# Block-diagonal attention scores on one Trainium2 core: heads 0 to 7 as two 64-row products on the two halves of the array

## The chip, the cores and the metric

The kernel runs on one core of one Trainium2 chip. The metric is the device time of one execution in microseconds (us). The kernel before took 1685.03 us as the median of three runs (1681.7 to 1687.27). All data are float32. The products run on TensorE (in the profile PE for the matmuls and PEld for the weight loads), the rest on VectorE (DVE), ScalarE (ACT) and GpSimd (POOL); SyncE (SP) issues most DMAs. For TensorE the profile gives a granted clock: 1.0 stands for 2.4 GHz, 0.5 for 1.2 GHz.

## The reference, cut to what matters

A batch of 16 images with 16 patch tokens each and 512 text tokens each is embedded to 528 tokens of 192 features. An attention block with 12 heads of 16 features and 64 landmarks follows, and then a soft mixture of 64 experts. The change is in the attention's first product, `sim1`: for each head, the 528 queries against the 64 landmark keys.

```python
sim1 = jnp.einsum('bhnd,bhmd->bhnm', q, k_landmarks)
attn1 = jax.nn.softmax(sim1, axis=-1)
attn2_inv = moore_penrose_iter_pinv(attn2, PINV_ITERS)
out = attn1 @ (attn2_inv @ (attn3 @ v))
out = out.transpose(0, 2, 1, 3).reshape(B, N, C)
out = out @ w_proj.T + b_proj
```

## The kernel before, in words

The program is a row of stages: setup, `landmarks`, `pseudo_inverse`, `attention`, `experts`, `combine`. The change is in `attention`, a loop with one turn for each image. Each engine has its program written out by hand in order, and semaphores tie the engines together.

A turn of TensorE (`turn`) puts together three pieces of work for three images: the front of image i+1 (`scores`, `probs`, `out`, `out_img`), the tail of image i (`tail0` projects the attention's output, `tail1` turns the normed rows, `tail2` makes the router's logits), and the router of image i-1 (`tail3` to `tail5`). The order is: scores 0, scores 1, part of tail0, scores 2, the rest of tail0, probs 0, scores 3, tail3, probs 1, scores 4, probs 2, tail4, probs 3, probs 4, tail5, out, out_img, tail1, tail2. Before the first turn stands a front of image 0 alone; turn 0 has no router work; fourteen turns (1 to 14) have all three pieces; two short turns at the end have no front.

The 528 tokens are cut into five chunks: chunk 0 is the 16 patch tokens, chunks 1 to 4 have 128 text tokens each. For each chunk `scores` (lines 1400 to 1415) makes two products. Their stationary operand is the chunk's queries `qb`: 128 rows (8 heads of 16 features) by 16 or 128 columns. Their moving operand is `kl`, 12 heads by 64 landmarks: GpSimd (`keys`) spreads the landmark keys over it with a mask, so that the columns of head h are zero outside that head's 16 rows. The first product (line 1413) has 512 columns, heads 0 to 7. The second (line 1414) has 256 columns, heads 8 to 11, out of the second group of 128 rows. The result, 768 columns, begins at the start of a pair of PSUM banks: `S0` (banks 0 and 1) for chunks 0, 2 and 4, `S1` (banks 2 and 3) for chunks 1 and 3. `out_img` later writes 64 columns at the start of bank 0.

A float32 product is two passes on TensorE. Each pass is a record of its own in the trace, a LDWEIGHTS and a MATMUL; so 80 products of a line are x160.

For each chunk DVE (`front`) reads the 768 columns twice: a maximum for each head (line 1700) and the subtraction of it (line 1701). ACT takes the exponential (line 1589). TensorE transposes it (`probs`, line 1423), and ACT copies the transposed rows out (line 1584, `p1T`). DVE's order in a turn is: the router's maximum, front 0, front 1, part of tail0, front 2, the rest of tail0, front 3, front 4, the statistics of the layer norm (lines 1744 to 1750), the router's softmax (lines 1771 to 1775), the norm. ACT's lines 1622 (`eC`) and 1584 (`xs`) then feed TensorE's `tail5` (lines 1511 to 1514), behind which stand the products of `out` (line 1438) and all the rest of the turn.

The queries of image b+1 and its `kl` are loaded and made after scores 4 of image b, so the semaphore of scores 4 also releases SP and POOL.

Of the kernel before, what the change touches and what calls it, by code (L numbers as in the profile page):

```python
# [19 lines left out]
M = 64  # L20
# [3 lines left out]
NH, D = 12, H // 12  # L24
# [149 lines left out]
def build(nc, t):  # L174
    with ExitStack() as ctx:
# [63 lines left out]
        with ExitStack() as work:  # L239
            attention(nc, c, t, lambda n, s, d=F32: sb("at_" + n, s, d, work), sem)  # L240
# [1032 lines left out]
def attention(nc, c, t, sb, sem):  # L1273

    qb = sb("qb", [P, 2, N])
# [23 lines left out]
    F_ = Slots(sem, "at", AT_FRONT)  # L1299
# [4 lines left out]
    def two(product):  # L1304

        b0 = banks[F_.at[product][0]]
        return ps[:, b0:b0 + 2, :].rearrange("p k n -> p (k n)")

    def one(product):
        return ps[:, banks[R_.at[product][0]], :]  # L1310

# [13 lines left out]
    with nc.Block() as block:  # L1325
# [75 lines left out]
        def _(te):  # L1401
            def scores(k, b):
                c0, n = chunks[k]
                if k == 1:
                    te.wait_ge(F_.free("outB"), ONE + b)
                if k == 0:
                    te.wait_ge(q_in, b * 16 + 16)
                    te.wait_ge(kl_in, b + 1)
                    te.wait_ge(F_.free("out_img"), ONE + b)
                te.wait_ge(shifted, ONE + b * TILES + max(k - 1, 0))  # L1410
                out = two(f"scores{k}")
                klf = kl[:].rearrange("p h m -> p (h m)")
                nc.tensor.matmul(out[0:n, 0:512], qb[:, 0, c0:c0 + n], klf[:, 0:512], start=True, stop=True)  # L1413
                nc.tensor.matmul(out[0:n, 512:768], qb[:, 1, c0:c0 + n], klf[:, 512:768], start=True, stop=True  # L1414
                                 ).then_inc(F_.full(f"scores{k}"), 1)

            def probs(k, b):
                c0, n = chunks[k]
# [33 lines left out]
            def tail0(b, part):  # L1452

                for product in ("outA", "out_img", "outB"):
                    F_.wait_free(te, product, b)
                for k in ((4, 0, 1), (2, 3))[part]:
                    n, c0 = tiles[k]
                    product = "proj0" if k == 4 else f"proj{1 + k // 2}"
                    lo = H * (k % 2) if k < 4 else 0
                    if k in (4, 0, 2):  # L1460
                        R_.claim(te, product, b)
                    nc.tensor.matmul(one(product)[0:n, lo:lo + H], oA[:, c0:c0 + n], c.wprojT[:, 0, :], start=True, stop=False)
                    last = nc.tensor.matmul(one(product)[0:n, lo:lo + H], oB[:, c0:c0 + n], c.wprojT[0:M + 1, 1, :],
                                            start=False, stop=True)
                    if k in (4, 1, 3):
                        last.then_inc(R_.full(product), 1)

            def tail1(b):
                te.wait_ge(xn_in, b + 1)
                for k, (n, c0) in enumerate(tiles):  # L1470
                    R_.claim(te, f"xnT{k}", b)
                    for e in range(2):
                        last = nc.tensor.transpose(one(f"xnT{k}")[0:K2, P * e:P * e + P], xn[:, k, K2 * e:K2 * e + K2], c.ident)
                    last.then_inc(R_.full(f"xnT{k}"), 1)
# [49 lines left out]
            def turn(i, front=True, tail=True, router=True):  # L1524

                if front:
                    scores(0, i + 1)
                    scores(1, i + 1)
# [4 lines left out]
                if front:  # L1533
                    scores(2, i + 1)
# [153 lines left out]
        def _(ve):  # L1688
# [5 lines left out]
            def front(k, b):  # L1694

                c0, n = chunks[k]
                F_.wait_full(ve, f"scores{k}", b)
                src = two(f"scores{k}")[0:n, 0:NH * M].rearrange("p (h m) -> p h m", m=M)
                ve.wait_ge(shifted, ONE + b * TILES + max(k - 1, 0))
                ch.link(nc.vector.tensor_reduce(neg[0:n, k % 2, :], src, AX.X, ALU.max, negate=True))  # L1700
                nc.vector.tensor_tensor(e1[0:n, k, :].rearrange("p (h m) -> p h m", m=M), src,  # L1701
                                        neg[0:n, k % 2, :].unsqueeze(2).to_broadcast([n, NH, M]), ALU.add).then_inc(shifted, 1)
# [93 lines left out]
            def turn(i, front_=True, tail=True, router=True):  # L1796
# [3 lines left out]
                if front_:  # L1800
                    front(0, i + 1)
                    front(1, i + 1)
                if tail:
                    tail0(i, 0)
                if front_:
                    front(2, i + 1)
# [270 lines left out]
```

## Time and profile before

| | |
|---|---|
| median of 3 runs | 1685.03 us (1681.7 to 1687.27) |
| the profiled execution | 1686.15 us, its span 1684.5 us |
| TensorE (PE) busy in the span | 1366.5 us, 81% |
| VectorE (DVE) busy | 1033.7 us, 61% |
| ScalarE (ACT) busy | 723.5 us, 43% |
| mean granted clock | 0.884 |

A row of the timeline gives the start in us, the time to the end of the last instruction, the engine, the line, the operation, the tiles (out<-in), the shape as rows*columns of the stationary operand and rows x columns of the moving one, a count, and in brackets the idle time of the engine just before and what ended it. A row of busy time by stretch gives the stretch, its length, the busy time (and number of instructions) of PE, PEld, DVE, ACT and POOL in that order, the granted clock, the share of the DMA engines' time and GB/s. Matmuls are pipelined: the record of one is longer than the time until the next one may start.

### The profile page before, as it was taken

The page shows a single profiled execution, that of the slowest core. Times are in us where ns is not written, and L with a number is a line of the kernel's source. Part 1 is how long each engine was busy: PE and PEld are TensorE (multiplying, and loading weights), DVE is VectorE, ACT ScalarE, POOL GpSimd, SP SyncE. Part 2 cuts the span into 40 slices and gives each one's busy share as a digit, 9 for nine tenths or more (in the row PEclk, how much of TensorE's full clock was granted, in tenths as well). Part 3 has the DMA queues.
Part 4 walks back from the last instruction along what each step waited for, and adds up shares of the span by engine and source line. Part 5 has one row for each costly group of instructions (what it writes and reads, how often), then busy time and mean ns, then how long its engine had stood idle before and what let it go on. Part 6 is the DMA issues. An engine that isn't in the chain of part 4 may idle for free. (4 is left out here: it accounts for less than half of the span.)

```text
span 1684.5 us, 37466 instructions
## 1 busy us (share of the span) xinstructions
PE 1366.5 (81%) x13448; PEld 930.1 (55%) x13448; DVE 1033.7 (61%) x2866; ACT 723.5 (43%) x1518; POOL 471.9 (28%) x561
## 2 busy tenths in 40 slices
PE   5037988899888998899987988989889867767668
PEld 3025666666666666899974544545545432323245
DVE  4846888878888864666655776767767740101034
ACT  2124666556656644444534455554554531101100
POOL 3366566656665600222001110100111000000013
PEclk9558999989999979999988999999999978989865
DMA  5012122222222200000003000000100008898833
GB/s 105 21 45 76 55 78 72 64 61 68 74 70 63 70 20 23 17 22 22 23 15 143 17 29 19 29 19 16 29 19 16 16 7 355 320 372 331 328 94 135
DMA packets 45271, 141.35 MB, mean 84 GB/s; under 512 B 9013, under 2 KB 20890, under 8 KB 40986
## 3 DMA queue, kind: packets, MB, share of 16 engines
q1 hardware_dynamic: 29426, 108.29, 17.6%
q0 software_dynamic: 14592, 31.67, 6.9%
q8 instruction: 62, 1.02, 0.2%
q10 hardware_dynamic: 1176, 0.25, 0.1%
q14 instruction: 15, 0.12, 0.0%
HBM read 118.89 MB, written 21.28 MB: 83 GB/s over the span
## 5 line engine op out<-in xcount | busy, mean ns | idle before, releaser
L690 PE MATMUL psum<-lm_k,lm_ql 128*128 128x64 f32 (+1 forms) x384 | 122.2, 449 | 12.4 <-ACT lm_p L875 12.2
L669 PE MATMUL psum<-lm_hnT,late_room 96*128 96x288 f32 (+1 forms) x384 | 116.7, 453 | 13.9 <-ACT lm_hnT L794 13.9
L1922 PE MATMUL psum<-ex_w,ex_xg 64*32 64x512 f32 (+1 forms) x768 | 87.8, 597 | 46.6 <-DMA ex_w<-in_L_ffn_w 41.6
L1961 DVE COPY ex_hT<-psum 128x768 f32<-128x768 f32 x16 | 15.3, 958 | 162.5 <-PE psum L1932 162.5
L690 PEld LDWEIGHTS psum<-lm_k,lm_ql 128*128 128x128 f32 x384 | 68.3, 200 | 67.5 <-issue 54.7
L1700 DVE TENSOR_REDUCE at_neg<-psum 128x12 f32<-128x768 f32 (+1 forms) x80 | 76.0, 951 | 39.1 <-PE psum L1414 33.9
L875 ACT ACTIVATE lm_p<-psum,lm_small 128x576 f32<-128x576 f32 x96 | 70.4, 734 | 67.0 <-DVE lm_small L992 67.0
L669 PEld LDWEIGHTS psum<-lm_hnT,late_room 96*128 96x128 f32 x384 | 77.5, 212 | 35.1 <-ACT lm_hnT L794 17.6
L1954 ACT ACTIVATE ex_hs<-psum 128x768 f32<-128x768 f32 x16 | 13.0, 811 | 185.8 <-PE psum L1922 185.8
L1589 ACT ACTIVATE at_e<-at_e 128x768 f32<-128x768 f32 (+1 forms) x80 | 67.0, 837 | 58.5 <-DVE at_e L1701 57.4
L1413 PE MATMUL psum<-at_kl,at_qb 128*128 128x512 f32 (+1 forms) x160 | 84.9, 612 | 6.2 <-DMA at_qb<-q_rows 5.0
L1423 PE MATMUL psum<-const,at_e 128*128 128x128 f32 x480 | 69.2, 281 | 23.0 <-ACT at_p1T L1584 19.2
L1193 PE MATMUL psum<-pi_r,pi_q 64*64 64x80 f32 (+1 forms) x2304 | 83.9, 226 | 4.7 <-DVE pi_r L1245 4.6
L1584 ACT ACTIVATE at_p1T<-psum 128x256 f32<-128x256 f32 (+3 forms) x160 | 60.2, 427 | 58.4 <-PE psum L1423 58.1
L1212 ACT ACTIVATE pi_q<-psum 128x480 f32<-128x480 f32 x96 | 54.7, 570 | 68.0 <-PE psum L1186 68.0
L1193 PEld LDWEIGHTS psum<-pi_r,pi_q 64*64 64x64 f32 x2304 | 80.0, 133 | 6.6 <-DVE pi_r L1245 6.6
L1922 PEld LDWEIGHTS psum<-ex_w,ex_xg 64*32 64x32 f32 x768 | 25.0, 120 | 100.3 <-issue 48.9
L996 DVE COPY lm_p3T<-psum 128x512 f32<-128x512 f32 x96 | 65.9, 686 | 23.2 <-PE psum L707 23.2
L992 DVE TENSOR_REDUCE lm_small<-psum 128x1 f32<-128x576 f32 x96 | 71.0, 751 | 12.7 <-PE psum L690 12.7
L1701 DVE TENSOR_TENSOR at_e<-psum,at_neg 128x768 f32<-128x768 f32 (+1 forms) x80 | 76.4, 955 | 2.8
L1380 POOL COPY h<-at_hw 128x768 f32 (+1 forms) x16 | 13.2, 826 | 220.9 <-DVE at_hw L1730 220.9
L1423 PEld LDWEIGHTS psum<-const,at_e 128*128 128x128 f32 x480 | 53.8, 142 | 38.5 <-ACT at_p1T L1584 25.9
(289 smaller groups left out, 3382.9 us busy)
## 6 DMA issues: line engine op xcount, KB each, us to landing
ex_w<-in_L_ffn_w SPq DMA_DIRECT2D x32, 2304.0 KB, 12.6
q_rows<-lm_q SPq DMA_DIRECT2D x16, 528.0 KB
at_qb<-q_rows SPq DMA_DIRECT2D x16, 528.0 KB, 3.5
out<-h POOLq DMA_DIRECT2D x16, 384.0 KB, 2.9
attn_rows<-lm_x SPq DMA_DIRECT2D x16, 192.0 KB
pi_x_in<-attn_rows SPq DMA_DIRECT2D x16, 192.0 KB, 2.7
router_rows<-at_CT SPq DMA_DIRECT2D x16, 132.0 KB, 2.3
co_CT<-router_rows SPq DMA_DIRECT2D x16, 132.0 KB, 2.5
```

The source lines that it names most:

```text
L669: last = nc.tensor.matmul(ps[:, bank(product), 0:width], c.wT[:, e, lo:lo + P], hnT[:, e, c0:c0 + width], start=(e == 0), stop=(e == 1))
L690: last = nc.tensor.matmul(ps[:, bank(f"sim3_{p}") + c0 // 512, 0:n], ql[:, 2 * p:2 * p + 2, :], src[:, c0:c0 + n], start=True, stop=True)
L875: nc.scalar.activation(p3[:, p % 3, :], src, ACT.Exp, bias=small[:, 3, p:p + 1], accum_out=small[:, 4, p:p + 1]).then_inc(exp3, 1)
L992: nc.vector.tensor_reduce(small[:, 3, p:p + 1], src, AX.X, ALU.max, negate=True).then_inc(max3, 1)
L996: nc.vector.tensor_copy(p3T[:, 0:TT, p, :], ps[:, bank(f"p3T_{p}"), :].rearrange("p (k m) -> p k m", m=HW)).then_inc(S.free(f"p3T_{p}"), 1)
L1193: last = nc.tensor.matmul(bb[s][at, p, lo:EV], q[at, s, p, 0:M], r[at, s, p, lo:EV], start=True, stop=True)
L1413: nc.tensor.matmul(out[0:n, 0:512], qb[:, 0, c0:c0 + n], klf[:, 0:512], start=True, stop=True)
L1423: last = nc.tensor.transpose(out[:, P * p:P * p + P], e1[:, k, HW * p:HW * p + HW], c.ident)
L1589: nc.scalar.activation(e1[0:n, k, :], e1[0:n, k, :], ACT.Exp).then_inc(exp_in, 1)
L1700: ch.link(nc.vector.tensor_reduce(neg[0:n, k % 2, :], src, AX.X, ALU.max, negate=True))
L1701: nc.vector.tensor_tensor(e1[0:n, k, :].rearrange("p (h m) -> p h m", m=M), src, neg[0:n, k % 2, :].unsqueeze(2).to_broadcast([n, NH, M]), ...
L1922: last = nc.tensor.matmul(hid[u][R32 * j:R32 * j + R32, c0:c0 + n], x, w, start=(k == 0), stop=(k == 3))
```

## The change

`scores` makes the product of heads 8 to 11 first. Then it makes heads 0 to 7 as two products in place of one: rows 0 to 63 with columns 0 to 255 of `kl` (heads 0 to 3), and rows 64 to 127 with columns 256 to 511 (heads 4 to 7). The left-out quarters of the old product are zeros of the mask. The 768 result columns now lie at the end of the pair of banks, so that heads 0 to 3 are in the first bank (columns 256 to 511 of it) and heads 4 to 7 in the second (columns 0 to 255 of it), with heads 8 to 11 behind them. The semaphore is raised by the last half. DVE reads the moved columns.

```diff
+    def score_columns(k):
+
+        return two(f"scores{k}")[:, 1024 - NH * M:1024]
...
-                out = two(f"scores{k}")
+                out = score_columns(k)
                 klf = kl[:].rearrange("p h m -> p (h m)")
-                nc.tensor.matmul(out[0:n, 0:512], qb[:, 0, c0:c0 + n], klf[:, 0:512], start=True, stop=True)
-                nc.tensor.matmul(out[0:n, 512:768], qb[:, 1, c0:c0 + n], klf[:, 512:768], start=True, stop=True
-                                 ).then_inc(F_.full(f"scores{k}"), 1)
+                nc.tensor.matmul(out[0:n, 512:768], qb[:, 1, c0:c0 + n], klf[:, 512:768], start=True, stop=True)
+                for half in range(2):
+                    rows = slice(M * half, M * half + M)
+                    cols = slice(256 * half, 256 * half + 256)
+                    last = nc.tensor.matmul(out[0:n, cols], qb[rows, 0, c0:c0 + n], klf[rows, cols], start=True, stop=True)
+                last.then_inc(F_.full(f"scores{k}"), 1)
...
-                src = two(f"scores{k}")[0:n, 0:NH * M].rearrange("p (h m) -> p h m", m=M)
+                src = score_columns(k)[0:n].rearrange("p (h m) -> p h m", m=M)
```

## Rows read from the trace of the kernel before

**Rows 1.** Page: the costliest groups (line, shapes, count | busy, mean ns | idle before).

```profile
L1700 DVE TENSOR_REDUCE at_neg<-psum 128x12 f32<-128x768 f32 (+1 forms) x80 | 76.0, 951 | 39.1 <-PE psum L1414 33.9
L1922 PE MATMUL psum<-ex_w,ex_xg 64*32 64x512 f32 (+1 forms) x768 | 87.8, 597 | 46.6 <-DMA ex_w<-in_L_ffn_w 41.6
```

**Rows 2.** Busy time by stretch: the dense part of one turn.

```profile
1048.67:1064.33 15.66, 15.41 (x78) 10.15 (x78) 12.64 (x20) 7.92 (x17) 3.17 (x4) 1.00 0.10 35
```

**Rows 3.** Timeline of TensorE: the first product of turns 2 and 14.

```profile
956.54 1.03 PE L1413 MATMUL psum<-at_kl,at_qb 128*16 128x512 f32 x2
...
1325.16 0.60 PE L1413 MATMUL psum<-at_kl,at_qb 128*16 128x512 f32 x1
```

**Rows 4.** Timeline: what the third, fourth and fifth chunk and the router's branch wait for.

```profile
1055.30 0.96 DVE L1700 TENSOR_REDUCE at_neg<-psum 128x12 f32<-128x768 f32 x1 [0.53 <-PE psum L1414]
1058.56 0.96 DVE L1700 TENSOR_REDUCE at_neg<-psum 128x12 f32<-128x768 f32 x1 [0.84 <-PE psum L1414]
1061.05 0.96 DVE L1700 TENSOR_REDUCE at_neg<-psum 128x12 f32<-128x768 f32 x1 [0.54 <-PE psum L1414]
1066.56 0.42 ACT L1622 ACTIVATE at_eC<-at_eC 128x256 f32<-128x256 f32 x1 [0.89 <-DVE at_eC L1775]
1067.97 0.87 PE L1511 MATMUL psum<-const,at_xs 128*128 128x128 f32 x3 [1.37 <-ACT at_xs L1584]
```

**Rows 5.** Timeline of TensorE: chunk 2, and chunks 0 and 1 with their neighbours.

```profile
1053.72 1.02 PE L1413 MATMUL psum<-at_kl,at_qb 128*128 128x512 f32 x2
1054.58 0.59 PE L1414 MATMUL psum<-at_kl,at_qb 128*128 128x256 f32 x2
1055.01 0.49 PE L1462 MATMUL psum<-wprojT,at_oA 128*128 128x192 f32 x2
...
1079.39 1.03 PE L1413 MATMUL psum<-at_kl,at_qb 128*16 128x512 f32 x2
1080.26 0.59 PE L1414 MATMUL psum<-at_kl,at_qb 128*16 128x256 f32 x2
1080.78 1.12 PE L1413 MATMUL psum<-at_kl,at_qb 128*128 128x512 f32 x2
1081.74 0.59 PE L1414 MATMUL psum<-at_kl,at_qb 128*128 128x256 f32 x2
1082.27 0.50 PE L1462 MATMUL psum<-wprojT,at_oA 128*16 128x192 f32 x2
```

**Rows 6.** Timeline of TensorE: a change from 128 rows to 64.

```profile
187.48 0.27 PE L707 MATMUL psum<-const,lm_p 128*128 128x128 f32 x1
187.68 0.27 PE L723 MATMUL psum<-lm_x2T 64*64 64x64 f32 x2
```

**Rows 7.** Timeline of TensorE: products on separate parts of the array.

```profile
1072.26 1.02 PE L1438 MATMUL psum<-at_p1T,at_zb 128*32 128x512 f32 x4
1073.12 1.02 PE L1438 MATMUL psum<-at_p1T,const 128*32 128x512 f32 x4
...
749.81 0.58 PE L1193 MATMUL psum<-pi_r,pi_q 64*64 64x80 f32 x12
```

**Rows 8.** Busy time by stretch, round the falls of the clock.

```profile
897.07:944.86 47.79, 39.95 (x251) 24.56 (x247) 35.38 (x92) 23.72 (x49) 7.35 (x12) 1.00 0.11 38
944.86:948.27 3.41, 3.12 (x16) 1.56 (x20) 2.78 (x15) 1.84 (x5) 0.00 (x0) 0.50 0.00 0
1064.33:1067.74 3.41, 1.30 (x10) 0.83 (x8) 2.74 (x18) 2.01 (x5) 0.00 (x0) 1.00 0.00 0
1067.74:1071.15 3.41, 3.18 (x16) 1.56 (x20) 2.72 (x15) 1.87 (x4) 0.00 (x0) 0.50 0.00 0
1344.22:1347.63 3.41, 3.14 (x16) 1.56 (x20) 2.73 (x15) 1.83 (x4) 0.00 (x0) 0.50 0.00 0
```

**Rows 9.** Timeline: the front of image 0.

```profile
873.23 1.89 PE L1413 MATMUL psum<-at_kl,at_qb 128*16 128x512 f32 x2 [5.03 <-DMA at_qb<-q_rows]
876.06 0.95 DVE L1700 TENSOR_REDUCE at_neg<-psum 16x12 f32<-16x768 f32 x1 [4.88 <-issue]
```

## The prediction

> **What bounds the kernel now.** I read the costliest groups first, then the busy time by stretch, then the timeline of one turn of the attention stage, then the waits on its chain.
>
> The stages follow each other, so what attention loses or gains moves all that is behind it. The experts, next in line, wait for their weights' DMA [rows 1], and those loads need room that attention gives free at its end; they start earlier or later with it. So the whole price of the change is read from the attention stage.
>
> Inside it one turn repeats. Turn 2 starts at 956.54 and turn 14 at 1325.16 [rows 3], 30.72 us a turn. In the first 15.66 us of a turn TensorE is busy for 15.41 [rows 2]: there it is the bound. DVE waits for it ahead of the third, fourth and fifth chunk, 0.53, 0.84 and 0.54 us [rows 4], always for line 1414, the last score product. After the fifth chunk the chain leaves TensorE: DVE finishes its statistics and the router's subtraction without a long wait, ACT waits 0.89 us for that (line 1622), and TensorE waits 1.37 us for ACT ahead of line 1511 [rows 4]. From line 1511 on TensorE's order holds the turn again. So the chain of a turn is: the score products up to the fifth chunk, DVE, ACT, line 1511, TensorE. A fifth chunk that is ready earlier brings the end of the turn forward, as long as DVE can follow: its three waits sum to 1.91 us, which is the room.
>
> **The change, step by step.** I take prices at the full clock. A 512-column product, two passes, holds TensorE for 1054.58 - 1053.72 = 0.86 us, a 256-column one for 1055.01 - 1054.58 = 0.43 [rows 5], one pass for 0.21. The last pass is done 0.38 us after it starts (0.59 less 0.21).
>
> *Removed:* one product of 0.86 a chunk. *Added:* two of 256 columns on different rows. If they run side by side they cost 0.43 together, so 0.43 a chunk is won. No row of before has two products on different rows and the same columns. The nearest show independent parts side by side: two products of line 1438 on different column strips pass 512 columns twice in 1073.12 - 1072.26 = 0.86, the time of one alone, and twelve passes of 80 columns on diagonal quarters (64 rows by 64) are done in 0.58 [rows 7], where one after the other they would need 12 x 0.067 = 0.80 and the last one's latency. So the ends are 0.43 and 0.86, and I take 0.43, since the second pattern already splits the rows.
>
> *A new change of shape.* Where the shape of the used array changes, the next product starts late. From 16 columns to 128, 1080.26 to 1080.78 is 0.52 in place of 0.43; from 128 to 16, 1081.74 to 1082.27 is 0.53 [rows 5]: 0.10 us. From 128 rows to 64, 0.20 passes between starts [rows 6], where 128 columns in one pass need 0.11: again 0.10. And behind a change the first weights are not loaded under the product before: 1080.78 to 1081.74 is 0.96 in place of 0.86, so 0.10 for 128 columns; with 16 columns 1079.39 to 1080.26 is 0.87, so 0.01 [rows 5]. A change costs 0.20 us, with 16 columns 0.11. Its lower end is nothing, if rows split with no drain; its upper end is 0.10 more, if the two halves' weights load one after the other.
>
> *Sum to the fifth chunk.* Chunk 0 gets one new change, into the halves (the one behind it is there already): 0.43 - 0.11 = 0.32. Chunk 1 too: 0.43 - 0.20 = 0.23. Chunks 2, 3 and 4 get two changes, in and out: for the stream 0.43 - 0.40 = 0.03 each. But the way out comes behind the semaphore: scores 2 is ready 1.45 us after its start now (1054.58 + 0.59 - 1053.72) and 0.43 + 0.10 + 0.10 + 0.21 + 0.38 = 1.22 after, 0.23 earlier. So the fifth chunk is ready 0.32 + 0.23 + 0.03 + 0.03 + 0.23 = 0.84 us earlier. With changes at nothing it would be 5 x 0.43 = 2.15; with halves' weights in series 0.84 - 4 x 0.10 = 0.44; with no overlap 0.84 - 5 x 0.43 = -1.31.
>
> The Trainium skill says under "TensorEngine Tiling (Array Packing)", Theoretical Speedup, that a dimension of at most 64 gives up to twice the speed; by that alone a turn would win 2.15 us and the kernel 34, and the rows on changes of shape are why I stay below it.
>
> *What costs nothing.* DVE's reads are the same 768 columns, across the same two banks. TensorE gets six passes and six weight loads a chunk in place of four; twelve in 0.58 us [rows 7] show that it issues them faster than that. No queue gets a new wait: SP and POOL still go by scores 4, which comes earlier. What is late next: of DVE's three waits I expect the first to shrink to about 0.1 (its chunk is ready 0.78 earlier, DVE itself only 0.32), and the other two to stay near 0.8 and 0.5.
>
> Fifteen turns have tail and front: 15 x 0.84 = 12.6. In the front of image 0, at half clock, DVE waits for chunk 0 [rows 9]; twice 0.32 is 0.65. Together 13.3 us.
>
> **The clock.** In each of turns 1 to 14 the granted clock falls to 0.5 for 3.41 us; the first fall is at 944.86, the last at 1344.22 [rows 8], 30.72 apart: turns and falls keep step. In the stretch before a fall TensorE was busy 1.30 us of 3.41, in the low stretch 3.18 [rows 8], with lines 1511 to 1438, at 1.2 GHz. At 2.4 GHz that work needs half, so a low stretch costs about 1.5 us. The stretch from 897.07 to 944.86, over a turn long, has no fall [rows 8].
>
> A turn that wants 0.84 less can stay in step only if its low stretch costs 0.84 more. But 3.41 at half speed costs 1.7 at the most, 0.2 above now. So I expect turn and fall to drift apart, and some turns to go without one. How many no row says. With all of them low the sum is 1685.0 - 13.3 = 1671.7; with none it is 14 x 1.5 = 21 less, 1650.7. I take 0.4 of the turns without, since the thin stretch stays in every turn: 8.4 less, **1663 us**. The profiled execution, 1686.15 (span 1684.5), would come to about 1664.5; the median stands 1.1 below it.
>
> **The rivals.**
> 1. *Forecast, with some turns at full clock:* 1651 to 1672, taken as 1663. Chance 0.56.
> 2. *All turns keep a low stretch:* 1671.7. For it: the thin stretch is unchanged. Against it: the drift. 0.10.
> 3. *In step:* turns stay at 30.72 and the low stretch takes the gain back. For it: twelve turns kept step within hundredths. Against it: the 0.2 us of room. Only image 0's front and turn 0 gain, 0.65 + 0.84: 1683.5. 0.12.
> 4. *Halves overlap in part.* Both write the same 128 partitions of PSUM, which no row of before shows at once. If the pair takes 0.60 in place of 0.43, 5 x 0.17 eats the 0.84: 1685. 0.06. The Trainium skill, "TensorE: Matmul & The Clock Gate", Part 3, measured 3.07 for four row tiles; as an estimate, the same share for two is 1.53, a pair of 0.56, 0.19 a turn and 1682; no run here shows it yet.
> 5. *Halves one after the other (slower).* The change then does not do what its words say: TensorE gets 0.40 more on each of chunks 2 to 4 and their semaphores are late, 1.31 a turn, 16 x 1.31 = 21: 1706, or down to 1685 where late turns lose their low stretch. It decides from a pair of 0.60 up. 0.10.
> 6. *Changes of shape cost less for rows:* up to 2.15 a turn, 16 x 2.15 = 34: 1651. Against it: the 0.10 in [rows 6]. 0.06.
>
> **How the numbers follow.** Faster by over 0.3% (5 us, about what a measurement of this kernel can tell from no change): cases 1, 2 and 6, 0.72. Within 0.3%: 3 and 4, 0.18. Slower: 5, 0.10. The predicted time is case 1's, 1663. The range, 1651 to 1684, holds cases 1, 2, 3 and 6, and with them the upper end of 0.44 a turn (weights in series, 1678 with every turn low); left out are 4 and 5, 0.16, and what noise takes off at the ends.
>
> **What would show it.** Right: the halves' first passes start within 0.02 us of each other, and both passes of both hold TensorE for about 0.53 with the exposed load; 0.31 between the last pass of heads 8 to 11 and the first of the halves; DVE's wait ahead of the third chunk near 0.1; turns of mixed length, near 28.4 without a low stretch and near 30 with one; fewer than 14 falls of the clock, or falls no longer 30.72 apart. Wrong: halves 0.43 apart; a second change of weights exposed; turns still 30.72 apart; the 1.37 wait ahead of line 1511 grown by what the front won.

## The result, and the profile after

The changed kernel took 1662.6 us, the median of four runs (1655.7 to 1664.17), against 1684.31 us before (1681.7 to 1687.27, four runs). The ratio is 0.9863, with a 95% interval of 0.983 to 0.9895. Single runs of the kernel before lay between 1677.66 and 1693.23 us over all the comparisons below, so turn lengths, read from the traces to 0.01 us, carry most of what follows.

The score products first. These are rows of TensorE's timeline of the changed kernel, in a turn that starts at 1013.17; line 1417 is now the product of heads 8 to 11, line 1421 the two halves. The last row asks for the moment 1014.95 to 1015.0 alone.

```profile
1013.17 0.61 PE L1417 MATMUL psum<-at_kl,at_qb 128*16 128x256 f32 x2
1013.71 0.61 PE L1421 MATMUL psum<-at_kl,at_qb 64*16 64x256 f32 x4
1014.25 0.70 PE L1417 MATMUL psum<-at_kl,at_qb 128*128 128x256 f32 x2
1014.88 0.70 PE L1421 MATMUL psum<-at_kl,at_qb 64*128 64x256 f32 x4
1015.51 0.50 PE L1469 MATMUL psum<-wprojT,at_oA 128*16 128x192 f32 x2
...
1017.67 0.59 PE L1417 MATMUL psum<-at_kl,at_qb 128*128 128x256 f32 x2
1018.20 0.70 PE L1421 MATMUL psum<-at_kl,at_qb 64*128 64x256 f32 x4
1018.83 0.59 PE L1469 MATMUL psum<-wprojT,at_oA 128*128 128x192 f32 x2
...
1014.88 0.49 PE L1421 MATMUL psum<-at_kl,at_qb 64*128 64x256 f32 x2
```

At 1014.95 two passes run at once: both had started within 0.12 us, where the two passes of one product start 0.21 apart. They are the first passes of the two halves, on the same columns of the array and the same PSUM partitions. All four passes hold TensorE for 0.63 us (1014.88 to 1015.51): 0.10 for weights that nothing hides, 2 x 0.21, and 0.10 for the next change of shape. From heads 8 to 11 into the halves it is 0.53 (1017.67 to 1018.20), again 0.10 over the 0.43 of [rows 5].

DVE's waits for the third, fourth and fifth chunk, and TensorE's wait ahead of the router's transposes (line 1518, line 1511 before), from the timeline of the same turn:

```profile
1019.04 0.96 DVE L1707 TENSOR_REDUCE at_neg<-psum 128x12 f32<-128x768 f32 x1
1022.26 0.96 DVE L1707 TENSOR_REDUCE at_neg<-psum 128x12 f32<-128x768 f32 x1 [0.81 <-PE psum L1421]
1024.68 0.96 DVE L1707 TENSOR_REDUCE at_neg<-psum 128x12 f32<-128x768 f32 x1 [0.47 <-PE psum L1421]
...
1031.60 0.73 PE L1518 MATMUL psum<-const,at_xs 128*128 128x128 f32 x3 [1.16 <-ACT at_xs L1591]
```

The fifth chunk is taken up 1024.68 - 1013.17 = 11.51 us into the turn; before, it was 1061.05 - 1048.67 = 12.38 [rows 2, 4]. It is 0.87 earlier. Against [rows 4], the first of DVE's three waits is gone and the other two are nearly what they were. TensorE's wait is 1.16 in place of 1.37, so it has not taken the front's gain back.

Now the clock. The first two rows are busy time by stretch for two whole turns of the changed kernel (columns as ahead of the prediction), the third is one of its low stretches, and the fourth a low stretch in turn 0:

```profile
984.73:1013.17 28.44, 24.87 (x170) 14.69 (x169) 21.51 (x62) 15.91 (x35) 3.67 (x6) 1.00 0.08 24
1013.17:1043.15 29.98, 26.42 (x171) 15.08 (x170) 21.51 (x62) 15.92 (x35) 3.68 (x6) 0.94 0.07 23
...
1031.77:1035.18 3.41, 3.41 (x20) 1.27 (x23) 2.40 (x13) 2.01 (x6) 0.00 (x0) 0.50 0.00 0
915.72:919.13 3.41, 3.41 (x18) 1.03 (x12) 0.50 (x3) 2.63 (x6) 0.00 (x0) 0.50 0.00 0
```

Turns are of two kinds now: 28.44 us with the clock at 1.0 throughout (28.69 in turn 1), and 29.96 to 30.09 with one low stretch of 3.41. Of turns 1 to 14, eight have a fall and six have none; before, all fourteen had one [rows 8]. Turns 1 to 13 take 29.31 us on average, 1.42 less than the 30.74 of before.

The 22.0 us between the two profiled spans (1684.47 and 1662.49) come from these places. Turns 1 to 14, from the first product of turn 1 to the first projection of the short turns behind them, give 430.86 - 411.52 = 19.3. These are the ends of that stretch, the kernel before first:

```profile
925.60 0.60 PE L1413 MATMUL psum<-at_kl,at_qb 128*16 128x512 f32 x1
1356.46 0.32 PE L1462 MATMUL psum<-wprojT,at_oA 128*16 128x192 f32 x1 [0.50 <-ACT at_rT L1584]
...
925.95 0.39 PE L1417 MATMUL psum<-at_kl,at_qb 128*16 128x256 f32 x1
1337.47 0.48 PE L1469 MATMUL psum<-wprojT,at_oA 128*16 128x192 f32 x2 [0.50 <-ACT at_rT L1591]
```

The front of image 0 and turn 0 together are 1.05 *longer* (a fall of the clock came into turn 0). The experts and what follows are 3.0 shorter, and the stages before attention 0.7. The change touches neither, and I count both as variation: over all the traces of this study, the part behind attention takes 324.5 to 328.0 us, whatever the turns were, and attention starts at 868.2 to 883.0.

### The profile page after: what moved, and what is told of

The parts are those of the page before. It is cut to its first block and busy times, and to the rows that moved or that the text cites. A ratio compares the mean times of both kernels' runs of the same rounds, so it can differ in the third digit from the quotient of the medians.

```text
span 1662.5 us, 37786 instructions
## 1 busy us (share of the span) xinstructions
PE 1344.5 (81%) x13608; PEld 918.9 (55%) x13608; DVE 1033.1 (62%) x2866; ACT 722.9 (43%) x1518; POOL 470.9 (28%) x561
## 5 line engine op out<-in xcount | busy, mean ns | idle before, releaser
L669 PE MATMUL psum<-lm_hnT,late_room 96*128 96x288 f32 (+1 forms) x384 | 120.1, 464 | 13.9 <-ACT lm_hnT L794 13.9
L1186 PE MATMUL psum<-pi_ev 64*64 64x80 f32 x1920 | 69.7, 229 | 0.0
```

What stands on the lines that cost most here:

```text
L669: last = nc.tensor.matmul(ps[:, bank(product), 0:width], c.wT[:, e, lo:lo + P], hnT[:, e, c0:c0 + width], start=(e == 0), stop=(e == 1))
L1186: last = nc.tensor.matmul(a[s][at, p, :], x[at, s, p, 0:M], x[at, s, p, :], start=True, stop=True)
```

## The experiments

Each has its expectation as it stood on record. "Turn at full clock" means a turn whose granted clock is 1.0 throughout.

**1. New order and new columns, but no halves.**

```diff
-                    last = nc.tensor.matmul(out[0:n, cols], qb[rows, 0, c0:c0 + n], klf[rows, cols], start=True, stop=True)
+                    last = nc.tensor.matmul(out[0:n, cols], qb[:, 0, c0:c0 + n], klf[:, cols], start=True, stop=True)
```

> The new order and the new columns are kept, but both halves are products of all 128 rows by 256 columns, so nothing runs side by side and no shape changes. Theory A (the gain is side-by-side work less the changes of shape, and turns keep step with the falls of the clock where a turn would want about 29.2 us at full clock): a chunk holds TensorE for 3 x 0.43 = 1.29 us as before, turns 30.7 us apart, 14 falls of the clock, 1684 us (1679 to 1689). Rival R1 (order and place of the columns in the banks bring part of the gain): turns below 30.5, under 1678 us.

Measured: 1686.81 us (ten runs), ratio to before 1.001 (0.9982 to 1.0038). Every turn has its fall. Order and place of the columns bring nothing that can be seen; R1 is out. The starts of turns 1 and 2 and of the last two of the loop, from the timeline:

```profile
936.63 0.39 PE L1417 MATMUL psum<-at_kl,at_qb 128*16 128x256 f32 x1
...
967.83 0.39 PE L1417 MATMUL psum<-at_kl,at_qb 128*16 128x256 f32 x1
...
1306.36 0.39 PE L1417 MATMUL psum<-at_kl,at_qb 128*16 128x256 f32 x1
...
1337.10 0.39 PE L1417 MATMUL psum<-at_kl,at_qb 128*16 128x256 f32 x1
```

The first of these turns takes 31.20 us, the last 30.74. Between them the lengths are 30.87, 30.87, 30.85, 30.81, 30.76 and then 30.72 to 30.75. This kernel's turns come into step with the falls, which lie 30.72 apart throughout.

**2. Both halves on rows 0 to 63.**

```diff
-                    last = nc.tensor.matmul(out[0:n, cols], qb[rows, 0, c0:c0 + n], klf[rows, cols], start=True, stop=True)
+                    last = nc.tensor.matmul(out[0:n, cols], qb[0:M, 0, c0:c0 + n], klf[0:M, 0:256], start=True, stop=True)
```

> Both halves use rows 0 to 63 (heads 4 to 7 get the scores of heads 0 to 3), so they queue behind each other on one half of the array, with all changes of shape kept. Theory A: the halves' first passes lie 0.43 us apart in place of 0.01, the fifth chunk is ready 5 x 0.43 = 2.15 us later than in the changed kernel, a turn at full clock wants 28.4 + 2.15 = 30.6; turns come out at 30.6 to 30.9 with few falls of the clock or none, 1680 to 1690 us. Rival R2 (the clock plays no part, time is the sum of the path): 1662.6 + 16 x 2.15 = 1697 us, and 14 falls. Rival R3 (halves cost the same on one half as on two): 1663 us.

Measured: 1703.35 us, ratio 1.0116 (1.0066 to 1.0167): slower than before. Two products of its timeline and a wait ahead of line 1518 in a turn without a fall; then a turn at full clock, the stretches of two falls, and the low part of the front of image 0:

```profile
1001.67 1.13 PE L1421 MATMUL psum<-at_kl,at_qb 64*128 64x256 f32 x4
1002.73 0.50 PE L1469 MATMUL psum<-wprojT,at_oA 128*16 128x192 f32 x2
...
1111.78 0.30 PE L1518 MATMUL psum<-const,at_xs 128*128 128x128 f32 x1 [1.56 <-ACT at_xs L1591]
```

```profile
1091.24:1121.78 30.54, 27.00 (x171) 16.35 (x170) 21.55 (x62) 16.04 (x35) 3.67 (x6) 1.00 0.07 22
1141.61:1148.44 6.83, 6.12 (x26) 2.13 (x28) 3.14 (x17) 4.67 (x10) 0.00 (x0) 0.50 0.08 20
1175.74:1179.15 3.41, 3.41 (x16) 1.53 (x20) 2.53 (x14) 1.87 (x5) 0.00 (x0) 0.50 0.00 0
870.27:902.68 32.41, 27.97 (x82) 14.49 (x84) 9.55 (x10) 8.16 (x16) 3.62 (x5) 0.50 0.42 163
```

The halves now take 1.06 us (1001.67 to 1002.73) in place of 0.63: exactly the 0.43 that side-by-side work wins. R3 is out. A turn at full clock is 30.54, as forecast (30.6). The time was not as forecast. Of turns 1 to 14, eight had no fall and took 30.54 to 30.60, as Theory A had it. In the other six stood three falls of 6.83 us, each with one of 3.41 in the turn behind it, and made those turns about 33.4 and 32.1 long. The front of image 0 ran at half clock for nearly all of its length and took 34.48 us, against 26.15 in the kernel before. Against the profiled execution of the kernel before, turns 1 to 14 lost 10.9 us, and the front and turn 0 lost another 11.2. Theory A was right on the products and wrong on what the clock does with a longer path.

**3 and 4. The thin stretch filled, in the kernel before and in the changed one.** The thin stretch is the one ahead of the router's transposes, where TensorE waits for ACT. To fill it, the fifth chunk's transposes are made twice, over the same values.

```diff
-                for p in range(PAIRS):
+                for p in list(range(PAIRS)) * (2 if k == TT else 1):
```

> The kernel before, with the six transposes of the fifth chunk's probabilities made twice (the second time over the same values), in the thin stretch ahead of line 1511 where TensorE waits 1.37 us. Theory A (the fall of the clock follows the thin stretch and costs 1.5 us a turn): the falls vanish in most turns, turns come out at 29.2 to 29.4 us in place of 30.72, 14 x 1.4 = 20 us less, 1664 us (1659 to 1672). Rival R2 (low stretches cost nothing on the path): 1684 us, or 14 x 0.65 = 9 more.

> The changed kernel with the same six transposes made twice. Theory A: all turns like its turns without a fall, 28.4 to 28.6 us in place of a mean of 29.3, 14 x 0.8 = 11 us less than 1662.6: 1651 us (1647 to 1656). Rival R2: 1663 us or more.

Measured: 1668.24 us, ratio to before 0.9894 (0.9843 to 0.9944), for the kernel before with the fill; 1650.84 us, ratio 0.9804 (0.9759 to 0.985), for the changed kernel with it. R2 is out. Busy time from 925 us to the end of turn 14, and the starts of turns 2 and 14, of the kernel before with the fill:

```profile
925.00:1340.00 415.00, 373.16 (x2327) 224.59 (x2326) 303.65 (x874) 225.27 (x479) 49.06 (x80) 1.00 0.07 22
```

```profile
958.17 0.60 PE L1413 MATMUL psum<-at_kl,at_qb 128*16 128x512 f32 x1
...
1309.79 0.60 PE L1413 MATMUL psum<-at_kl,at_qb 128*16 128x512 f32 x1
```

And the same of the changed kernel with the fill:

```profile
925.00:1320.00 395.00, 353.50 (x2431) 212.67 (x2429) 297.83 (x865) 221.30 (x474) 49.00 (x80) 1.00 0.08 23
```

```profile
949.04 0.39 PE L1417 MATMUL psum<-at_kl,at_qb 128*16 128x256 f32 x1
...
1290.27 0.39 PE L1417 MATMUL psum<-at_kl,at_qb 128*16 128x256 f32 x1
```

None of turns 1 to 14 has a fall any more: more work for TensorE, a faster kernel. Turns are 351.62 / 12 = 29.30 us before and 341.23 / 12 = 28.44 after. With the clock out of the way the change is worth 0.86 us a turn. The rest of its 1.42 is falls that it does without.

**5 and 6. The kernel before, with the fifth chunk's 512-column product made twice, and three times.**

```diff
-                nc.tensor.matmul(out[0:n, 0:512], qb[:, 0, c0:c0 + n], klf[:, 0:512], start=True, stop=True)
+                for _ in range(2 if k == TT else 1):
+                    nc.tensor.matmul(out[0:n, 0:512], qb[:, 0, c0:c0 + n], klf[:, 0:512], start=True, stop=True)
```

(3 in place of 2 in the second.)

> The kernel before, with the fifth chunk's 512-column product made twice: 0.86 us more of TensorE work a turn, on the path. Theory A (turns keep step with the falls of the clock): at full clock a turn wants 29.30 (as measured with the doubled transposes) + 0.86 = 30.16; the mean turn stays at 30.7, with falls in fewer of the turns than 14, and the time stays at 1685 (1680 to 1692). Rival R2 (time is the sum of the path): 30.72 + 0.86 = 31.58 a turn, 1685 + 15 x 0.86 = 1698 us.

> The same product made three times: 1.72 us more a turn. Theory A: a turn at full clock wants 31.02; turns at 31.0 with few falls, 1685 + 15 x 0.3 = 1690 us (1686 to 1698; more if falls come in pairs, as they did once in seven turns with both halves on the same rows). Rival R2: 32.44 a turn, 1685 + 15 x 1.72 = 1711 us.

Measured: 1707.24 us, ratio 1.0129 (1.0096 to 1.0162), and 1726.03 us, ratio 1.0224 (1.0187 to 1.0262). Both theories miss, and on the same side. Three turn starts of the first, its wait ahead of the router's transposes in the turn before these and in the first of them, and the falls of the same two turns:

```profile
1149.14 0.60 PE L1414 MATMUL psum<-at_kl,at_qb 128*16 128x512 f32 x1
...
1182.27 0.60 PE L1414 MATMUL psum<-at_kl,at_qb 128*16 128x512 f32 x1
...
1214.00 0.60 PE L1414 MATMUL psum<-at_kl,at_qb 128*16 128x512 f32 x1
...
1137.57 0.30 PE L1512 MATMUL psum<-const,at_xs 128*128 128x128 f32 x1 [1.84 <-ACT at_xs L1585]
1169.33 0.87 PE L1512 MATMUL psum<-const,at_xs 128*128 128x128 f32 x3 [1.87 <-ACT at_xs L1585]
```

```profile
1138.03:1141.44 3.41, 3.41 (x18) 1.24 (x21) 2.15 (x11) 2.23 (x6) 0.00 (x0) 0.50 0.00 0
1168.75:1175.57 6.82, 6.24 (x28) 2.15 (x30) 2.98 (x16) 4.63 (x10) 0.00 (x0) 0.50 0.08 20
```

Turns of 33.13 and 31.73 us alternate. The full-clock turn would be 29.30 + 0.86 = 30.16, so the one kind pays 3.0 us for a fall of 6.83 and the other 1.6 for one of 3.41. The extra product holds back DVE and ACT, so TensorE's wait ahead of line 1512 grows from 1.37 [rows 4] to 1.87: the thin stretch becomes longer. But it does so in every turn, 1.84 in the turn of the short fall and 1.87 in that of the long one, so why every second fall is twice as long is not shown. Turns do not take an addition up into a shorter low stretch. 0.86 on the path cost 1.65 us a turn (mean 32.39 against 30.74), as 0.86 off the path won 1.42.

**7 and 8. Three 64-row products a chunk, without and with the fill.** Heads 8 to 11 have only 64 rows that count, so in chunks 1 to 4 they too can go on one half.

```diff
-        return two(f"scores{k}")[:, 1024 - NH * M:1024]
+        return two(f"scores{k}")[:, 0:NH * M]
...
-                nc.tensor.matmul(out[0:n, 512:768], qb[:, 1, c0:c0 + n], klf[:, 512:768], start=True, stop=True)
-                for half in range(2):
-                    rows = slice(M * half, M * half + M)
-                    cols = slice(256 * half, 256 * half + 256)
-                    last = nc.tensor.matmul(out[0:n, cols], qb[rows, 0, c0:c0 + n], klf[rows, cols], start=True, stop=True)
+                parts = ((0, 0, 0, 0), (512, 1, 0, 256), (256, 0, 1, 512))
+                for col, half, group, src in (parts if k else parts[2:] + parts[:2]):
+                    rows = slice(M * half, M * half + M) if k or not group else slice(0, P)
+                    last = nc.tensor.matmul(out[0:n, col:col + 256], qb[rows, group, c0:c0 + n], klf[rows, src:src + 256],
+                                            start=True, stop=True)
...
+                at = (0, 1, 4, 5, 2, 3)
...
-                    last = nc.tensor.transpose(out[:, P * p:P * p + P], e1[:, k, HW * p:HW * p + HW], c.ident)
+                    last = nc.tensor.transpose(out[:, P * p:P * p + P], e1[:, k, HW * at[p]:HW * at[p] + HW], c.ident)
```

> The changed kernel, with heads 8 to 11 too as a product of 64 rows on the first half in chunks 1 to 4 (their other 64 rows of the mask are zeros), last in order, so that a chunk is three 64-row products; the columns are kept as heads 0 to 3, 8 to 11, 4 to 7, so that each half of the array has a bank to itself. Theory A (a change of shape costs 0.20): chunk 1 loses one change, the other chunks keep their number and their time (0.10 + 0.10 + 0.86 + 0.20 as now), so a turn at full clock wants 28.43 - 0.20 = 28.23; with falls in half of the turns 1658 us (1652 to 1663). Rival R4 (the second product on the first half delays the semaphore, since nothing runs beside it): up to 0.2 a turn slower than the changed kernel, 1666 us.

> The same with the fifth chunk's transposes made twice. Theory A: all turns without a fall at 28.23, 1650.8 - 15 x 0.2 = 1648 us. Rival R4: 1651 or more.

Measured: 1661.53 us, ratio 0.9853 (0.9819 to 0.9886), and 1650.22 us, ratio 0.9784 (0.9747 to 0.9821). The starts of turns 2 and 14 of the filled kernel, and the low part of its front of image 0:

```profile
956.92 0.39 PE L1420 MATMUL psum<-at_kl,at_qb 128*16 128x256 f32 x1
...
1295.24 0.39 PE L1420 MATMUL psum<-at_kl,at_qb 128*16 128x256 f32 x1
```

```profile
871.39:894.05 22.66, 18.86 (x66) 11.93 (x66) 9.55 (x10) 6.98 (x14) 3.62 (x5) 0.50 0.37 140
```

Turns at full clock are 338.32 / 12 = 28.19 us, where 28.23 was expected (without the fill they alternate with 29.73). So the change of shape saved is worth 0.25, near the 0.20 expected, and R4 is out. But by the total neither can be told from its sister with two halves. In the profiled executions the front of image 0 is where the gain went: it ran at half clock for its first 22.66 us, and with turn 0 it took 57.05, against 52.14 in experiment 4. That this holds for the medians too is not shown, since the profiled execution of experiment 4 was its fastest (1645.43).

**9 and 10. Halves on chunks 0 and 1 alone, and on chunks 2 to 4 alone, both with the fill.**

```diff
-                    rows = slice(M * half, M * half + M)
+                    rows = slice(M * half, M * half + M) if k in (0, 1) else slice(0, P)
```

((2, 3, 4) in the second.)

> Halves on chunks 0 and 1 alone (in chunks 2 to 4 the two products of heads 0 to 7 have all 128 rows), with the fifth chunk's transposes made twice, so that no turn has a fall and turns can be compared to 0.01 us. Theory A (a change of shape costs 0.20, with 16 columns 0.11, and those behind chunks 0 and 1 were there already): a turn is 0.32 + 0.23 = 0.55 shorter than 29.30, 28.75. Rival R5 (the gain is the same for each chunk, 0.87 / 5): 28.95.

> Halves on chunks 2, 3 and 4 alone, with the same doubled transposes. Theory A: 0.03 + 0.03 + 0.23 = 0.29 shorter, 29.01, nearly all of it because the way out of the fifth chunk's change comes behind its semaphore. Rival R5: 29.30 - 3 x 0.17 = 28.78.

Measured: 1659.2 and 1663.54 us, one time each. The starts of turns 2 and 14, in the first and in the second:

```profile
956.30 0.39 PE L1417 MATMUL psum<-at_kl,at_qb 128*16 128x256 f32 x1
...
1301.53 0.39 PE L1417 MATMUL psum<-at_kl,at_qb 128*16 128x256 f32 x1
```

```profile
958.35 0.39 PE L1417 MATMUL psum<-at_kl,at_qb 128*16 128x256 f32 x1
...
1306.28 0.39 PE L1417 MATMUL psum<-at_kl,at_qb 128*16 128x256 f32 x1
```

345.23 / 12 = 28.77 and 347.93 / 12 = 28.99. Against 29.30 that is 0.53 for chunks 0 and 1 (0.55 expected) and 0.31 for chunks 2 to 4 (0.29 expected), together 0.84 where all five gave 0.86. R5 is out: two chunks bring nearly two thirds, because one of their two changes of shape was there already.

**11. As 8, with the transposes of all chunks doubled in the front of image 0.**

```diff
-                for p in list(range(PAIRS)) * (2 if k == TT else 1):
+                for p in list(range(PAIRS)) * (2 if k == TT or (isinstance(b, int) and b == 0) else 1):
```

> The three 64-row products with the doubled transposes, which in the front of image 0 are doubled for all five chunks. Theory A: the low stretch of 27 us in that front ends earlier and its first turn falls from 28.2 to about 25, 1650 - 3 = 1647 us. Rival R6 (DVE holds that front and the clock there is idle cost): 1650 us.

Measured: 1647.79 us (1647.02 to 1648.54), ratio to before 0.9782 (0.974 to 0.9823). The front and turn 0, by stretch, to be set against the row of experiment 8:

```profile
870.91:879.68 8.77, 8.68 (x30) 5.02 (x30) 5.72 (x6) 0.84 (x1) 0.00 (x0) 0.50 0.00 1
879.68:924.08 44.40, 33.93 (x262) 21.45 (x261) 23.78 (x59) 21.32 (x43) 7.84 (x13) 1.00 0.36 136
```

The low part falls from 22.66 to 8.77 us, and front and turn 0 together from 57.05 to 53.17. The front alone went to 27.12, not to 25; turn 0 won the rest. But that the doubled transposes did this is not shown. The front of experiment 4, where only the fifth chunk's transposes are doubled, left half clock just as early, after 8.70 us, and took 24.55:

```profile
868.20:876.90 8.70, 8.70 (x26) 3.95 (x26) 5.72 (x6) 1.42 (x4) 0.00 (x0) 0.50 0.00 1
```

How long that front stays at half clock differs that much from trace to trace, so one trace of each cannot decide between Theory A and R6. This is the lowest median of the study, but its interval does not part it from experiments 4 and 8.

## Why the prediction was right

**The products.** Right term by term. Side by side, 0.43 a chunk: shown by the two passes at 1014.95 and by experiment 2, which loses just that. Of the two ends, 0.43 and 0.86, the lower was right, and PSUM took both halves' writes to the same partitions, in two banks, at full rate (0.21 us for each pair of passes, as for one). The Trainium skill's 3.07 for four row tiles ("TensorE: Matmul & The Clock Gate", Part 3) would have made the pair 0.56 as an estimate; the page gives no number for two tiles, and here they took 0.43.

**The changes of shape.** Right: 0.10 for the late start and 0.10 for the open weights, in the rows after, and the turn of experiments 7 and 8 is 0.25 shorter for the one change that it does without. The bound of weights loaded in series did not come true. The Trainium skill's "up to 2x" ("TensorEngine Tiling (Array Packing)", Theoretical Speedup) holds for the pair, 0.86 to 0.43. The 2.15 a turn that the prediction worked out from it was two and a half times too high.

**The sum to the fifth chunk.** 0.84 forecast, 0.86 by experiments 3 and 4, split 0.53 and 0.31 as worked out. The sum over front and turn 0 (0.65 + 0.84) failed: the front went only from 26.15 to 26.08, and turn 0 from 26.22 to 27.34, since the clock fell in it, where it had not before.

**The clock.** The step that a turn cannot hold its old length was right: turns of 28.44 and 29.98 stand where 28.4 and near 30 were forecast. The share of 0.4 of turns without a fall was an estimate with no row behind it; that 6 of 14 is 0.43 is luck. Turns 1 to 14 won 19.3 us, forecast 11.8 + 8.4 = 20.2. That the total met 1663 within a microsecond is partly luck: the loss in turn 0 was made good by 3.7 us in stages that the change does not touch.

**The rivals.** All turns low, and in step, fell with the two kinds of turns. Partial overlap, and cheaper changes of shape, fell with the rows. Halves in series did not happen, and experiment 2 prices it: 1703 us. That this is near the 1706 of the plain sum is luck, since turns 1 to 14 lost 10.9 of the 14 x 1.31 = 18.3 us and a low front of image 0 brought much of the rest. The milder end that I gave it, 1685, where late turns would do without their falls, came half true: eight of the fourteen turns did without. But in experiments 2, 5 and 6 a longer path also brought longer falls.

**What stays open.** What decides in which turns the clock falls, and for how long. That the falls of turns 1 to 14 hang on the thin stretch is shown by experiments 3 and 4, where filling it removed them all. The length of TensorE's wait in it does not decide by itself: in turns 2 to 14 it is 1.56 to 1.60 us in experiment 2, with a fall in five of them, and 1.37 to 1.42 in the kernel before, with a fall in each. Why the changed kernel's falls come 30.72 or 58.03 us apart is open too.

## What to carry to other kernels

Count changes of array shape before splitting a product: here each half-array pair won 0.43 us and each new change cost 0.20, so two of the five chunks brought most of the gain. Put the split where a change of shape stands already, and the way out of it behind the semaphore that others wait for. And look for a thin stretch ahead of a low clock: 0.65 us of idle TensorE time filled with repeated work took 17 us off the kernel before and about 12 off the changed one.

## What the runs showed that I had not expected

A path longer by 0.86 us cost 1.65 us a turn, since the low stretches doubled in every second turn (6.83 us in place of 3.41); I had expected the clock to take such a length up. And a turn once out of step comes back to it slowly: in experiment 1 the turns went from 31.20 to 30.74 us over some seven turns, while the falls stood 30.72 apart from the first.
